# Cross attention: one VectorE operation takes both halves of a chunk of row maxima

### What is the reference?

```python
a = jax.nn.softmax(jnp.einsum('bhsd,bhtd->bhst', q, k) * D ** (-0.5), axis=-1)
...
o = jnp.einsum('bhst,bhtd->bhsd', a, v)
...
scores = jnp.einsum('bhnd,bhmd->bhnm', qh, kh) * scale
attn = jax.nn.softmax(scores, axis=-1)
out = jnp.einsum('bhnm,bhmd->bhnd', attn, vh)
```

### What does the change do?

`max_ps[0]`, `max_ps[1]` become one semaphore, as do `max_read[0]`, `max_read[1]`. VectorE waits until half 1 of the chunk is in PSUM and reduces both banks in one operation, with 1000 elements on each partition where two operations had 500 each. TensorE waits, ahead of half 0 of a chunk, for this one reduction of the earlier chunk in the same banks, and does not wait ahead of half 1. The order of the matmuls and the banks are as before.

```diff
                 def maximum(b, m):
 
                     g = b + BATCH * call
-                    for t in range(2):
-                        v.wait_ge(max_ps[t], g * CHUNKS + m + 1)
-                        bank = max_bank(b, m, t)
-                        if m < HQ_TILES:
-                            dst, src = mx[:, m, t:t + 1], PS[:, bank, 0:SPAN0]
-                        else:
-                            r = 2 * (m - HQ_TILES)
-                            n = min(2, HQ_TILES - r)
-                            dst = mx[:, r:r + n, 2 + t:3 + t].rearrange("p r a -> p (r a)")
-                            src = PS[:, bank, 0:n * SPAN1].rearrange("p (r k) -> p r k", k=SPAN1)
-                        v.tensor_reduce(dst, src, AX.X, ALU.max).then_inc(max_read[t], 1)
+                    v.wait_ge(max_ps, g * CHUNKS + m + 1)
+                    bank = max_bank(b, m, 0)
+                    if m < HQ_TILES:
+                        dst, src = mx[:, m, 0:2], PS[:, bank:bank + 2, 0:SPAN0]
+                    else:
+                        r = 2 * (m - HQ_TILES)
+                        n = min(2, HQ_TILES - r)
+                        dst = mx[:, r:r + n, 2:4].rearrange("p r a -> p a r")
+                        src = PS[:, bank:bank + 2, 0:n * SPAN1].rearrange("p a (r k) -> p a r k", k=SPAN1)
+                    v.tensor_reduce(dst, src, AX.X, ALU.max).then_inc(max_read, 1)
...
-                    if b == 0 and m >= 2 or b == 1 and m < LEAD:
-                        pe.wait_ge(max_read[t], CHUNKS * g + m - 1)
-                    elif g:
-                        pe.wait_ge(max_read[t], CHUNKS * g + (m if b else 0))
+                    if t == 0 and (b == 0 and m >= 2 or b == 1 and m < LEAD):
+                        pe.wait_ge(max_read, CHUNKS * g + m - 1)
+                    elif t == 0 and g:
+                        pe.wait_ge(max_read, CHUNKS * g + (m if b else 0))
...
-                    ins.then_inc(max_ps[t], 1)
+                    if t == 1:
+                        ins.then_inc(max_ps, 1)
```

More of the change, by code:

```diff
@@ L295, in build_program @@
         q_copied = sem("q_copied")
-        max_ps = [sem("max_ps_0"), sem("max_ps_1")]
-        max_read = [sem("max_read_0"), sem("max_read_1")]
+        max_ps = sem("max_ps")
+        max_read = sem("max_read")
         negm_ready = sem("negm_ready")
@@ L1115, in maximum @@
                     g = b + BATCH * call
-                    for t in range(2):
-                        v.wait_ge(max_ps[t], g * CHUNKS + m + 1)
-                        bank = max_bank(b, m, t)
-                        if m < HQ_TILES:
-                            dst, src = mx[:, m, t:t + 1], PS[:, bank, 0:SPAN0]
-                        else:
-                            r = 2 * (m - HQ_TILES)
-                            n = min(2, HQ_TILES - r)
-                            dst = mx[:, r:r + n, 2 + t:3 + t].rearrange("p r a -> p (r a)")
-                            src = PS[:, bank, 0:n * SPAN1].rearrange("p (r k) -> p r k", k=SPAN1)
-                        v.tensor_reduce(dst, src, AX.X, ALU.max).then_inc(max_read[t], 1)
+                    v.wait_ge(max_ps, g * CHUNKS + m + 1)
[8 more added lines that the diff above has]
+                    v.tensor_reduce(dst, src, AX.X, ALU.max).then_inc(max_read, 1)
                     if m == CHUNKS - 1:
-                        for t in range(2):
-                            v.wait_ge(max_read[t], (g + 1) * CHUNKS)
+                        v.wait_ge(max_read, (g + 1) * CHUNKS)
                         v.tensor_reduce(negm[:, :], mx[:, :, :], AX.X, ALU.max, negate=True).then_inc(negm_ready, 1)
@@ L1635, in row_maxima @@
                     if b == 0:
-                        for t in range(2):
-                            pe.wait_ge(max_read[t], CHUNKS * (g + 1))
+                        pe.wait_ge(max_read, CHUNKS * (g + 1))
                     pe.transpose(PS[0:HQ_TILES, 4, 0:128], negm[:, :], ident[:, :]).then_inc(negT_ps, 1)
```

### Where does the old version spend its time?

How to read it: one execution, slowest core, us unless ns; L and a number is a source line. 1 busy time by engine, 2 the same in 40 slices (tenths; PEclk the granted TensorE clock), 3 DMA queues, 4 the chain that set the end, 5 groups by cost and what they waited for, 6 DMA issues and landing times.

```text
span 816.6 us, 12525 instructions
## 1 busy us (share of the span) xinstructions
PE 713.9 (87%) x4712; PEld 453.3 (56%) x4712; DVE 458.7 (56%) x1140; ACT 334.3 (41%) x496; POOL 287.0 (35%) x196
## 2 busy tenths in 40 slices
PE   1867679999999997879998999999999996667993
PEld 0555335555555553448996565565555553355883
DVE  6695946556765532466554665655666412667124
ACT  1622255554545553314222754544444442231340
POOL 4224053211222000201321668778787782001110
PEclk9966865999999999799999989999999998987998
DMA  6400200000000000210223000110010001000120
GB/s 197 150 2 1 62 1 0 1 13 13 13 1 14 13 13 12 85 45 34 83 75 79 0 22 20 32 32 12 23 31 13 13 13 51 1 1 26 52 77 12
DMA packets 23987, 27.31 MB, mean 33 GB/s; under 512 B 8957, under 2 KB 15589, under 8 KB 23933
## 3 DMA queue, kind: packets, MB, share of 16 engines
q1 hardware_dynamic: 23933, 26.59, 10.8%
HBM read 26.13 MB, written 0.28 MB: 32 GB/s over the span
## 4 chain that ended last, share of the span: by engine, by line
PE 68%; DVE 21%; DMA 4%; issue 2%; ACT 2%; SPq 1%; POOL 1%; DVEq 0%; ACTq 0%
PE PS L1678 17%; PE PS L1658 16%; PE PS L1628 9%; PE PS L1816 7%; PE PS L1801 7%; DMA craw<-in_ctx 4%; DVE mx L1126 4%; PE PS L1418 3%; DVE outs L1151 2%; PE PS L1410 2%; DVE cst L1249 2%; PE PS L1690 1%; PE PS L1595 1%; PE PS L1400 1%; PE PS L1773 1%
## 5 line engine op out<-in xcount | busy, mean ns | idle before, releaser
L1126 DVE TENSOR_REDUCE mx<-PS 128x1 f32<-128x500 f32 (+2 forms) x352 | 212.2, 649 | 112.4 <-PE PS L1628 111.1
L827 ACT ACTIVATE P<-PS 125x896 f32<-125x896 f32 x192 | 171.1, 918 | 177.9 <-PE PS L1658 163.9
L1628 PE MATMUL PS<-Kh,Qh 64*128 64x500 f32 (+1 forms) x448 | 129.6, 387 | 5.5 <-DVE mx L1126 2.5
L625 POOL TENSOR_TENSOR sums<-sums,P 125x896 f32<-125x896 f32 x48 | 101.3, 2109 | 36.7 <-ACT P L827 34.8
L1628 PEld LDWEIGHTS PS<-Kh,Qh 64*128 64x128 f32 x448 | 70.2, 195 | 77.9 <-issue 41.6
L655 POOL TENSOR_TENSOR wl<-we,wh 128x1024 fp32r<-128x1024 f32 (+1 forms) x16 | 30.0, 1882 | 214.9 <-DVE wh L1221 214.9
L1658 PE MATMUL PS<-Ql,Kh 64*125 64x448 f32 x384 | 99.9, 404 | 0.0
L604 POOL TENSOR_TENSOR Kl<-Y,Kh 128x750 fp32r<-128x750 f32 x16 | 29.1, 1824 | 159.8 <-ACT Y L806 119.2
L1658 PE MATMUL PS<-Qh,Kh 64*125 64x448 f32 x384 | 83.5, 372 | 0.0
L1678 PE MATMUL PS<-P,craw 125*64 125x448 f32 x384 | 82.8, 552 | 0.0
L1678 PE MATMUL PS<-P,XX 125*64 125x448 f32 x384 | 82.5, 551 | 0.0
(11 more groups left out here) (229 smaller groups left out, 973.2 us busy)
## 6 DMA issues: line engine op xcount, KB each, us to landing
we<-in_W SPq DMA_DIRECT2D x16, 256.0 KB, 2.7
rden<-inverses SPq DMA_DIRECT2D x28, 112.0 KB, 2.7
craw<-in_ctx SPq DMA_DIRECT2D x1, 3000.0 KB
Y<-in_ctxT SPq DMA_DIRECT2D x8, 375.0 KB, 3.1
we<-in_gp SPq DMA_DIRECT2D x8, 256.0 KB, 2.8
we<-in_up SPq DMA_DIRECT2D x8, 256.0 KB, 3.3
we<-in_dp SPq DMA_DIRECT2D x8, 256.0 KB, 2.6
wA<-in_a_li SPq DMA_DIRECT2D x3, 256.0 KB, 6.0
```

Source lines behind the costliest of these rows:

```text
L625: pool.tensor_tensor(sums[:, m % 2], sums[:, m % 2], P[:, 1, :, t, :], ALU.add).then_inc(pair_added, 1)
L827: sc.activation(P[:, n % 2, h2, :, :], PS[0:KP, 2 * h2:2 * h2 + 2, 0:HALF], ACT.Exp, scale=scale) \
L1126: v.tensor_reduce(dst, src, AX.X, ALU.max).then_inc(max_read[t], 1)
L1628: ins = pe.matmul(PS[:, max_bank(b, m, t), k * n:(k + 1) * n], q[:, r * 128:(r + 1) * 128], Kh[64 * t:64 * t + 64, b % 3, o:o + n], start= ...
```

### How fast was the old version?

| quantity | value |
| --- | --- |
| median of 3 runs | 822.62 us (817.22 to 823.28) |
| profiled execution | 818.36 us, its span 816.6 us |
| TensorE matmuls busy | 713.9 us (87%) |
| VectorE busy | 458.7 us (56%) |
| ScalarE busy | 334.3 us (41%) |
| row maxima on VectorE (L1126) | 352 operations, 212.2 us busy |
| their matmuls on TensorE (L1628) | 448 operations, 129.6 us busy |
| mean granted TensorE clock | 0.92 |

### What was expected?

TensorE, waiting in program order for its one pair of maxima banks, was taken to bound both main loops. 35 * 0.5 + 35 * 0.3 = 28 us gave about 850 us, shaded to 849, range 836 to 858 us.

### What happened to the run time?

New time over old: 1.029, so slower.

The kernel after takes 845.12 us (842.33 to 847.3, 4 runs) against 822.29 us before, a ratio of 1.029 with a 95% interval of 1.0246 to 1.0334. The profiled execution took 842.33 us, its span 840.6 us, at a mean granted TensorE clock of 0.926 against 0.92 before.

A forecast was written before the change was run, and what follows sets the result against it.

The forecast's parts named there:

- TensorE bounds both main loops: Both main loops: TensorE in program order is the bound, with one pair of banks for the maxima; VectorE's release of it matters.
- 1000 elements take about 1.20 us: Row-max reduction on VectorE: one operation about 1.20 us against 1.27 us for two, gaining under 0.1 us per chunk.
- half 0 of the odd slot starts 0.65 us late in the first loop: Call 0: the reduction ends at 259.77, so the next chunk's half 0 starts near 259.85 instead of 259.20.
- the lost head start: Call 0: VectorE no longer begins half 0 at 258.37 while half 1 is computed, but at 258.57; half 0 0.65 us late.
- the turn grows by about 0.5 us in the first loop: Call 0 loop: half 0 0.65 us late, less half 1's old wait, gives about 0.5 us a turn, 17.5 us over 35.
- the wait of half 1 that disappears: Call 0, before: half 1 of the next chunk waits for its bank until 259.69; after the change this wait is gone.
- About 0.3 us a turn in the second loop: Call 1 loop: reduction ends about 563.1 against a half 0 start at 562.89; two more terms lie between; 10.5 us in all.
- 35 turns in each loop: Turns per call with a chunk in both slots: five of six per batch, seven batches prepared in the loop.
- the weighing of the odd slots is enough for VectorE: Odd slots of the loops: the weighing gives VectorE 1.7 us, claimed to be enough for its reduction.
- Nothing in the batch 0 stage: Batch 0 stage: minus or plus 1 us, as two pairs of banks alternate and query matmuls fill TensorE.
- The way to no loss: Two-bank reduction near 0.6 us in all frees the pair as early as before; time near 821 us; within 1%: 0.08.

### Why was the prediction right, and which term was mis-sized?

The forecast was 849 us, in a range of 836 to 858 us; 845.12 us was measured, with a ratio of 1.029 (1.0246 to 1.0334).

**The main cause.** In both main loops TensorE has one pair of PSUM banks for the row maxima, and the change gives that pair back later. 34 turns of each loop fill the pair twice, and the common ones grew by some 0.35 us each (3.92 to 4.27 us in the first loop, 3.94 to 4.30 us in the second). The two loops together grew by 23.5 us of the span's 24.0. Two things make it: VectorE begins only when both halves are in, and TensorE gets both banks back only at the end. With only the late start put into the kernel before, its loops grew by 13.8 us and the common turn of the first by 0.21. With only the common release they grew by 20.5 us and the turn by 0.29, of which about 0.10 comes from a second semaphore wait that this edit needs and the change does not. With both, and still two reductions, it was 33.6 us. Put together for the change: 0.21 for the late start, about 0.19 for the common release, less the 0.06 us by which the single operation ends sooner, is 0.34 us a turn.

**That TensorE bounds both main loops, and that the release of the banks matters: right.** VectorE's busy time fell by 10.9 us (458.7 to 447.8) while the kernel became slower. When the single reduction read only half of the columns, and so took 0.68 us instead of 1.20, the common turn of the first loop fell to 3.76 us and the kernel took 805.65 us, with the same semaphores and the same two-bank form.

**That 1000 elements take about 1.20 us, and one operation saves under 0.1 us of VectorE time: right.** The median was 1.200 us, against 1.27 us for two. The Trainium skill, "VectorE: DVE Perf Modes", in the section on the fixed extra latency, gives 120 cycles plus one per element at 0.96 GHz for a read of PSUM, an estimate of 1.17 us; the trace nearly agrees.

**That half 0 of the odd slot starts 0.65 us late in the first loop: right in size.** It went in 1.37 us into the turn before and 1.99 us after, 0.62 us late. The forecast called all of this the lost head start. The late start alone moved half 0 by only 0.11 us (to 1.48); the rest comes from the release in one, for which the forecast had no word of its own, though its working counted it.

**That the turn grows by about 0.5 us in the first loop, 17.5 us in all: the term that was mis-sized.** The common turn grew by 0.35 us and the loop by 13.1 us. The forecast took 0.15 us off the 0.65 for the wait of half 1 that disappears, and that was too little. Before, half 1 had its own wait for the second reduction, and the weighing came 0.91 us after half 0. After, nothing holds half 1, and the weighing comes 0.63 us after half 0, so 0.28 of the 0.62 us come back, not 0.15, and 0.34 are left. Put in another way: before, the turn was bound by the end of the second reduction already, at 1.81 us. After, the reduction ends at 1.94 us, and 0.63 instead of 0.42 us of matmuls wait behind it: 0.13 + 0.21 = 0.34 us. The kernel after with the last score term moved ahead of the wait had turns 0.20 us shorter (4.07 us).

**About 0.3 us a turn in the second loop, 10.5 us in all: near, in part by luck.** The common turn grew by 0.33 to 0.36 us and the loop by 10.4 us. Two more terms lie between the chunks there, and they fill part of the wait as forecast. In the kernel before, in a turn of call 1 whose first matmul starts at 530.89 us, the two halves of the odd slot's chunk are these rows:

```profile
532.64 0.39 PE L1628 MATMUL PS<-Kh,Qh 64*128 64x500 f32 x1
...
532.85 0.39 PE L1628 MATMUL PS<-Kh,Qh 64*128 64x500 f32 x1
```

Half 0 went in 1.75 us into the turn and half 1 at 1.96, when the second reduction had ended at 1.80: half 1 had no wait to lose. After, half 0 goes in at 2.00, 0.25 us late. The other 0.10 us is not in the forecast: half 1 follows half 0 by 0.31 us where TensorE has stood idle, and by 0.21 us in these rows. Against these larger turns stand the five with the divide of a batch, which grew by only 0.07 to 0.17 us.

**35 turns in each loop: one too many.** The first three chunks of batch 1 are made ahead of the loop, so 34 turns have a chunk in both slots, and 33 of them lie between the first and the last weighing. Without the five that the divide of a batch touches, 28 grew by 0.36 us on the average in the first loop and 0.35 in the second, 19.9 us together. The five grew by 0.37 to 0.98 us in the first loop and by 0.07 to 0.17 in the second, 3.5 us together. That the sum comes close to equal turns is luck. Turns without a chunk in the even slot kept their 3.77 and 3.91 us.

**That the weighing of the odd slots is enough for VectorE: right for the common turn, but not beside a divide.** The reduction of the odd slot's chunk ends 3.96 us into the turn, and the next half 0 goes in at 4.28. In the five turns of the first loop that a divide touches, VectorE comes to that reduction late and TensorE waits again, up to the 0.98 us above. The forecast had no term for it.

**Nothing in the batch 0 stage: right.** From the first matmul of the queries that run among its chunks to the first score it took 20.6 us before and 20.5 us after in call 0.

**The way to no loss** was a reduction near 0.6 us over both banks. It took 1.20 us, so that condition never held. With half of the columns it took 0.68 us, and then there was indeed no loss (805.65 us).

### What carries over to other kernels?

Joining two operations saved little here, 0.07 us of VectorE time, as the two had overlapped already. It delays the start of the work to the arrival of the last input, and the release of every buffer to the end of the whole; with a single set of buffers, as here, those delays fall on the engine that fills them. Look at who waits for the banks and at what stands behind that wait in program order, not at the busy share of the engine whose operations are joined. The Trainium skill, "Perfetto Trace Analysis", in the section on optimizing Scalar and DVE operations, says that larger operations can help "if the engine is saturated", and that where VectorE is not saturated but causes bubbles on other engines, "breaking up instructions may allow work to be completed sooner"; here VectorE was 56% busy over the whole span, and the two separate reductions were the faster form (822.29 against 845.12 us).

### What did the runs show that was not expected?

**The divide of a batch can take four times its own length.** In the kernel before, VectorE's product of ostage and rden took 0.60 us where GpSimd was idle, and 2.52 us in the second loop, where it began beside a GpSimd operation. Timeline of the kernel before:

```profile
297.82 0.60 DVE L1151 TENSOR_TENSOR outs<-ostage,rden 128x448 f32<-128x448 f32 x1
...
521.15 4.30 POOL L625 TENSOR_TENSOR sums<-sums,P 125x896 f32<-125x896 f32 x2 [1.88 <-ACT P L827]
523.41 2.52 DVE L1151 TENSOR_TENSOR outs<-ostage,rden 128x448 f32<-128x448 f32 x1
```

Timeline of the kernel whose single reduction reads half of the columns:

```profile
508.82 4.55 POOL L625 TENSOR_TENSOR sums<-sums,P 125x896 f32<-125x896 f32 x2 [1.88 <-ACT P L827]
510.70 0.71 DVE L1149 TENSOR_TENSOR outs<-ostage,rden 128x448 f32<-128x448 f32 x1
```

There VectorE is ready sooner. The divide begins some 0.2 us before the first of the two GpSimd operations ends (each takes 2.11 us in the kernel before), takes 0.71 us, and it is the GpSimd pair that is longer, 4.55 instead of 4.30 us. The turn with the divide fell from some 4.73 to 3.94 us in the second loop; five such turns are the 4.0 us by which that loop beat the kernel before (192.0 against 196.0 us). That is a part of why the total of 805.65 us came out below the 812 to 816 us expected. Another is that the kernel before took 817.01 us beside this run, and 822.29 us beside the change. The Trainium skill, "SBUF — State Buffer", section "SBUF: two separate sides", states that a VectorE operation with two SBUF inputs and a GpSimd operation that reads SBUF exclude one another on a shared pair of ports, for the whole of whichever started first. These rows agree with it, and so do all seven traces: 74 of their 112 divides begin while a GpSimd operation runs that has 0.12 to 2.06 us to go, and every one of them ends 0.48 to 0.49 us after that operation does. But no run here changed the GpSimd operation alone.

**In call 0 the divide also delays the turn more after the change.** It stands between the two reductions of a turn there, and the turns that it touches took 3.91 to 4.13 us before and 4.28 to 4.91 us after.

**A second wait on TensorE is seen.** Where half 0 waited on two semaphores it followed the end of the reduction by 0.15 us (268.21 to 268.36 with the common release put into the kernel before), and where it waited on one, by 0.05 us (264.00 to 264.05 in the kernel after). It is not the two reductions that make the difference: with those and only the late start, half 1 waited on one semaphore and followed by 0.06 us (260.54 to 260.60). No run changed the number of waits alone.
